# Message layer of a two-layer graph network: the summed messages stay in one PSUM bank, in (feature, column) order, and are rotated and scanned there

**Trace summary.** One profiled execution on the slowest core, in us unless ns is written; L12 is line 12 of the kernel. 1 busy time (PEld: TensorE's weight loads), 2 busy tenths in 40 slices (PEclk: granted clock), 3 DMA queues, 4 the chain that ended last, 5 costly groups with the idle time before them and its releaser, 6 DMA issues. The chain is left out here.

```text
span 5433.2 us, 36322 instructions
## 1 busy us (share of the span) xinstructions
PE 2326.1 (43%) x10405; PEld 1655.2 (30%) x10405; DVE 2682.9 (49%) x3111; ACT 822.0 (15%) x1332; POOL 3469.5 (64%) x3343
## 2 busy tenths in 40 slices
PE   0000000000000000013688777877877878888732
PEld 0000000000000000013455545654645555555522
DVE  6112222222221222334677767866857878677633
ACT  1000111101110111100122212221212222222100
POOL 6775766666656766462666656765747776677642
PEclk9999999999999999999899989988979999899865
DMA  3100111111110111011222212211212222222100
GB/s 80 21 18 22 26 23 30 24 28 25 30 24 18 34 24 30 22 22 22 42 45 46 48 37 44 52 42 38 51 34 46 48 45 49 44 45 48 40 19 13
DMA packets 179134, 190.03 MB, mean 35 GB/s; under 512 B 62610, under 2 KB 146213, under 8 KB 172583
## 3 DMA queue, kind: packets, MB, share of 16 engines
q1 hardware_dynamic: 72486, 134.98, 8.9%
q0 software_dynamic: 106624, 54.80, 7.0%
HBM read 126.92 MB, written 62.61 MB: 35 GB/s over the span
## 5 line engine op out<-in xcount | busy, mean ns | idle before, releaser
L523 POOL DMA_INDIRECT got<-x_d,idx x1568 | 1766.3, 1126 | 919.6 <-issue 510.4
L754 PE MATMUL ps_r<-wc,hid 128*128 128x256 f32 x3136 | 1025.5, 410 | 450.1 <-ACT hid L627 251.4
L696 PE MATMUL ps_r<-hot_j,hot_p 128*128 128x98 bf16 x1568 | 145.9, 282 | 2137.9 <-issue 1123.6
L842 DVE TENSOR_TENSOR hot_p<-ps_r,dst_p 128x2048 bf16<-128x2048 f32 x98 | 223.7, 2282 | 1646.3 <-remote 1438.1
L1236 DVE TENSOR_TENSOR prod<-ps_r,f_along 128x1024 f32<-128x1024 f32 x392 | 478.7, 1221 | 707.0 <-remote 530.5
L696 PEld LDWEIGHTS ps_r<-hot_j,hot_p 128*128 128x128 bf16 x1568 | 124.9, 141 | 2158.9 <-issue 1159.1
L754 PEld LDWEIGHTS ps_r<-wc,hid 128*128 128x128 f32 x3136 | 528.4, 205 | 641.5 <-issue 521.6
L756 PEld LDWEIGHTS ps_r<-wc,hid 128*128 128x128 f32 x3136 | 638.8, 204 | 138.5 <-issue 40.4
L756 PE MATMUL ps_r<-wc,hid 128*128 128x128 f32 x3136 | 642.6, 287 | 36.6 <-issue 36.2
L483 POOL DMA_INDIRECT got<-in_x_dram,idx_deep x448 | 441.3, 985 | 242.8 <-issue 136.3
L483 POOL DMA_INDIRECT f_across<-in_x_dram,idx_deep x448 | 428.6, 957 | 194.8 <-issue 143.7
(11 more groups left out here) (149 smaller groups left out, 2361.5 us busy)
## 6 DMA issues: line engine op xcount, KB each, us to landing
run_d<-runs_t SPq DMA_DIRECT2D x196, 256.0 KB
hid<-weight_t SPq DMA_DIRECT2D x98, 512.0 KB
got<-x_d,idx POOLq DMA_INDIRECT x1568
got<-in_x_dram,idx_deep POOLq DMA_INDIRECT x448
f_along<-in_x_dram,idx_deep POOLq DMA_INDIRECT x448
f_across<-in_x_dram,idx_deep POOLq DMA_INDIRECT x448
frame_d<-x_sb SPq DMA_DIRECT2D x7, 1008.0 KB
frame<-frame_d SPq DMA_DIRECT2D x98, 72.0 KB
```

Source lines behind the costliest of these rows:

```text
L523: pool.indirect_dma_start(got[k][:, t, :], None, x1_d, bass.IndirectOffsetOnAxis(ap=idx[k][:, t:t + 1], axis=0)).then_inc(got2_landed[k], 16)
L696: mm = pe.matmul(counts, hot_p[k][:, t, :], hot_j[k][:, t, :], start=(first and k == 0 and t == 0), stop=(last and k == 1 and t == T - 1), ...
L754: pe.matmul(ps_r[:, g % 2, t // 2, 256 * (t % 2):256 * (t % 2) + 256], h, wc[:, 0:256], start=True, stop=True)
L842: s.mark(dve.tensor_tensor(hot_p[k][:, :, :], spread(iota, 1, T), spread(dst_p[:, cut], 2, P), ALU.is_equal))
```

**Old kernel.**

- time, median of 3 (lowest to highest): 5480.21 us (5474.15 to 5501.86)
- profiled execution: its time, its span: 5434.98 us, 5433.2 us
- TensorE busy over the span: 2326.1 us (43%)
- VectorE busy: 2682.9 us (49%)
- ScalarE busy: 822.0 us (15%)
- GpSimd busy: 3469.5 us (64%)
- same, from 4000 to 4500 us (in layer 1): TensorE 398.21, VectorE 370.60, ScalarE 108.80, GpSimd 348.02 us of 500
- granted TensorE clock in that stretch: 0.92

**Reference program.**

```
def _L0_gnn_ref(hn, src, dst):                       # mean of the gathered rows over each destination node
    msgs = hn[src]
    sums = jax.ops.segment_sum(msgs, dst, num_segments=12500)
    deg = jax.ops.segment_sum(jnp.ones((dst.shape[0],)), dst, num_segments=12500)
    return jnp.where(deg[:, None] > 0, sums / jnp.maximum(deg[:, None], 1.0), 0.0)
...
# layer 1: 8 scalars and 8 vectors of 3 per node; R is a two-layer net of the edge's weight, Y its spherical harmonics
R = jax.nn.relu(abs_distances[:, None] @ w1 + b1) @ w2 + b2          # 200000 x 384
Y = spherical_harmonics(rel_vec)
Fj = features[src]
...
acc = acc + _NORM[i] * jnp.einsum('euv,ef,evi,ofi->euo', Rb[..., k], Yf, Fb, C)
...
out = out.at[dst].add(msg)
...
x = _layernorm(x + _L0_gnn_ref(x, src, dst), axis=-1)
x = _layernorm(x + _L1_gnn_ref(x, edge_weight, edge_attr_3, edge_index, w1, b1, w2, b2), axis=-1)
```

**Modification.** Each batch's messages are summed into a bank of their own (`terms2[k]`, k the batch's parity) in (feature, column) order: the matmuls of `add_halves` write their output at a stride of 16 elements. `turn_back` reads the vectors there, and `add_axes` writes the rotated vectors over them in the same bank. VectorE scans the bank, so both copies of ScalarE into `terms` are gone. The running sums carried from the batch before are no longer an extra column: VectorE adds them, times the mask `same`, to column 0 of the bank (`carry`) and waits for that before the scan, which is 512 instead of 544 wide. Layer 0 uses the same `carry` in place of a copy. In the TensorE program the first three matmuls of `add_halves` now stand ahead of `add_axes`.

```diff
@@ -51,7 +51,7 @@
...
-STEPS = {"layer0": 4, "layer1": 14}
+STEPS = {"layer0": 4, "layer1": 16}
@@ -132,9 +132,8 @@
...
         got = [sb(f"got{k}", [P, T, D]) for k in range(2)]
-        terms = [sb(f"terms{k}", [P, D, T + 1]) for k in range(2)]
-        masks = [sb(f"masks{k}", [P, D, T + 1]) for k in range(2)]
-        runs = [sb(f"runs{k}", [P, D, T + 1]) for k in range(2)]
+        masks = [sb(f"masks{k}", [P, D, T]) for k in range(2)]
+        runs = [sb(f"runs{k}", [P, D, T]) for k in range(2)]
         runs_t = [sb(f"runs_t{k}", [P, T, D]) for k in range(2)]
@@ -195,8 +194,8 @@
...
         iota = ps_r[:, 1, 1, 0:P]
-        terms0 = [ps_r[:, 0, 1:3, :].rearrange("p b x -> p (b x)")[:, 0:D * (T + 1)].rearrange("p (f t) -> p f t", t=T + 1),
-                  ps_m[:, :, :].rearrange("p b x -> p (b x)")[:, 0:D * (T + 1)].rearrange("p (f t) -> p f t", t=T + 1)]
+        terms0 = [bank.rearrange("p (f t) -> p f t", t=T) for bank in (ps_r[:, 0, 1, :], ps_m[:, 0, :])]
+        terms2 = [ps_m[:, k, :].rearrange("p (f t) -> p f t", t=T) for k in range(2)]
@@ -245,13 +244,10 @@
...
         summed = sem("summed")
-        m0_copied = sem("m0_copied")
         masks2_ready = sem("masks2_ready")
         back_ready = sem("back_ready")
-        rotated_out = sem("rotated_out")
         axes_summed = sem("axes_summed")
         frame_b_loaded = pair("frame_b_loaded")
-        carried = sem("carried")
         pos_ready = sem("pos_ready")
@@ -546,16 +542,16 @@
...
             def spread_masks(b, k, done):
-                act.copy(masks[k][:, :, 1:T + 1],
-                         spread(same[:, bass.ds(b * T, T)], 1, D)).then_inc(done, 1)
+                act.copy(masks[k][:, :, 1:T],
+                         spread(same[:, bass.ds(b * T + 1, T - 1)], 1, D)).then_inc(done, 1)
             def turn_runs(k, done):
-                act.copy(runs_t[k][:, :, :], runs[k][:, :, 1:T + 1].rearrange("p f t -> p t f")
+                act.copy(runs_t[k][:, :, :], runs[k][:, :, :].rearrange("p f t -> p t f")
                          ).then_inc(done, 1)
...
                 act.wait_ge(got1_landed[slot], landed)
-                act.copy(terms0[k][:, :, 1:T + 1], got_deep[slot].rearrange("p t f -> p f t")
+                act.copy(terms0[k][:, :, :], got_deep[slot].rearrange("p t f -> p f t")
                          ).then_inc(terms1_ready, 1)
@@ -596,24 +592,14 @@
...
-            def scalars_and_masks(b, k):
-                act.wait_ge(summed, b + 1)
+            def masks2(b, k):
                 if not isinstance(b, int) or b > 1:
                     act.wait_ge(scanned, BATCHES + b - 1)
-                act.copy(terms[k][:, 0:MUL, 1:T + 1],
-                         ps_m[:, 0, :].rearrange("p (t o) -> p o t", o=D)[:, 0:MUL, :]).then_inc(m0_copied, 1)
                 spread_masks(b, k, masks2_ready)
-            def vectors(b, k):
-                act.wait_ge(axes_summed, b + 1)
-                act.copy(terms[k][:, MUL:D, 1:T + 1].rearrange("p (u i) t -> p t i u", i=3),
-                         ps_m[:, 1, 0:T * 3 * MUL].rearrange("p (t i u) -> p t i u", i=3, u=MUL)
-                         ).then_inc(rotated_out, 1)
-
             def carry_and_turn(b, k):
...
                 act.wait_ge(scanned, BATCHES + b + 1)
-                act.copy(terms[1 - k][:, :, 0:1], runs[k][:, :, T:T + 1]).then_inc(carried, 1)
                 if not isinstance(b, int) or b > 1:
@@ -627,7 +613,7 @@
...
                     if not isinstance(b, int) or b > 1:
-                        scalars_and_masks(b - 2, k)
+                        masks2(b - 2, k)
                     act.wait_ge(got2_landed[k], 16 * T * (i + 1))
@@ -638,7 +624,6 @@
...
                     if not isinstance(b, int) or b > 1:
-                        vectors(b - 2, k)
                         carry_and_turn(b - 2, k)
@@ -647,8 +632,7 @@
...
             for b in (BATCHES - 2, BATCHES - 1):
-                scalars_and_masks(b, b % 2)
-                vectors(b, b % 2)
+                masks2(b, b % 2)
                 carry_and_turn(b, b % 2)
@@ -727,22 +711,19 @@
...
                     pe.wait_ge(halves_ready, GROUPS * (b + 1))
-                    if not isinstance(b, int) or b > 0:
-                        pe.wait_ge(back_ready, b)
-                        pe.wait_ge(m0_copied, b)
+                    if not isinstance(b, int) or b > 1:
+                        pe.wait_ge(scanned, BATCHES + b - 1)
                 for v in vs:
-                    mm = pe.matmul(ps_m[:, 0, :], ident[:, :], halves[k][:, v, :, :].rearrange("p t o -> p (t o)"),
+                    mm = pe.matmul(terms2[k].rearrange("p o t -> p t o"), ident[:, :], halves[k][:, v, :, :],
                                    start=(v == 0), stop=(v == MUL - 1))
...
-            def add_axes(b):
+            def add_axes(b, k):
                 pe.wait_ge(back_ready, b + 1)
-                if not isinstance(b, int) or b > 0:
-                    pe.wait_ge(rotated_out, b)
                 for a in range(3):
-                    mm = pe.matmul(ps_m[:, 1, 0:T * 3 * MUL], ident[:, :],
-                                   back[:, a].rearrange("p t i u -> p (t i u)"), start=(a == 0), stop=(a == 2))
+                    mm = pe.matmul(terms2[k][:, MUL:D, :].rearrange("p (u i) t -> p t i u", i=3), ident[:, :],
+                                   back[:, a], start=(a == 0), stop=(a == 2))
                 mm.then_inc(axes_summed, 1)
@@ -763,10 +744,10 @@
...
                     radial(b, k, 1)
-                    if not isinstance(b, int) or b > 1:
-                        add_axes(b - 2)
                     if not isinstance(b, int) or b > 0:
                         add_halves(b - 1, 1 - k, (0, 1, 2))
+                    if not isinstance(b, int) or b > 1:
+                        add_axes(b - 2, k)
                     radial(b, k, 2)
@@ -781,9 +762,9 @@
...
                 layer1(i)
-            add_axes(BATCHES - 2)
+            add_axes(BATCHES - 2, 0)
             add_halves(BATCHES - 1, 1, tuple(range(MUL)))
-            add_axes(BATCHES - 1)
+            add_axes(BATCHES - 1, 1)
@@ -952,7 +933,7 @@
...
             split_dst()
-            s.mark(dve.memset(runs[1][:, :, T:T + 1], 0.0))
+            s.mark(dve.memset(runs[1][:, :, T - 1:T], 0.0))
             for k in range(2):
@@ -1027,9 +1008,13 @@
...
-                s.mark(dve.tensor_copy(terms0[k][:, :, 0:1], runs[1 - k][:, :, T:T + 1]))
-                s.settle()
+                carry(b, k, terms0[k])
                 scan_terms(k, terms0[k])
+
+            def carry(b, k, added):
+                s.mark(dve.scalar_tensor_tensor(added[:, :, 0], runs[1 - k][:, :, T - 1], same[:, bass.ds(b * T, 1)],
+                                                added[:, :, 0], ALU.mult, ALU.add))
+                s.settle()
@@ -1153,13 +1138,12 @@
...
                 dve.wait_ge(scanned, BATCHES * (layer + 1))
-                dve.tensor_copy(tail[:, :], runs[1][:, :, T]).then_inc(tail_ready[layer], 1)
+                dve.tensor_copy(tail[:, :], runs[1][:, :, T - 1]).then_inc(tail_ready[layer], 1)
                 chunks()
...
             dve.wait_ge(tail_ready[0], 1)
-            s.mark(dve.memset(terms[0][:, :, 0:1], 0.0))
             dve.wait_ge(ngot_used[0], CHUNKS)
@@ -1170,14 +1154,13 @@
...
                 dve.wait_ge(summed, b + 1)
-                dve.wait_ge(m0_copied, b + 1)
                 if isinstance(b, int):
...
                     dve.wait_ge(axes_summed, b)
-                m = ps_m[:, 0, :].rearrange("p (t o) -> p t o", o=D)
+                m = terms2[k].rearrange("p o t -> p t o")
                 for a in range(3):
@@ -1197,12 +1180,12 @@
...
-                dve.wait_ge(rotated_out, b + 1)
+                dve.wait_ge(axes_summed, b + 1)
                 dve.wait_ge(masks2_ready, b + 1)
-                if not isinstance(b, int) or b > 0:
-                    dve.wait_ge(carried, b)
                 dve.wait_ge(runs_turned, BATCHES + b - 1)
-                scan_terms(k, terms[k][:, :, :])
+                dve.wait_ge(scanned, BATCHES + b)
+                carry(b, k, terms2[k])
+                scan_terms(k, terms2[k])
...
                 for k in range(2):
```

More of the change, by code:

```diff
@@ L1028, in scan @@
             def scan(b, k):
-                s.mark(dve.tensor_copy(terms0[k][:, :, 0:1], runs[1 - k][:, :, T:T + 1]))
+                carry(b, k, terms0[k])
+                scan_terms(k, terms0[k])
+            def carry(b, k, added):
+                s.mark(dve.scalar_tensor_tensor(added[:, :, 0], runs[1 - k][:, :, T - 1], same[:, bass.ds(b * T, 1)],
+                                                added[:, :, 0], ALU.mult, ALU.add))
                 s.settle()
-                scan_terms(k, terms0[k])
             def scan_terms(k, added):
```

**Effect.** Slower: a run takes 3.4% more time than it did.

| | before | after |
|---|---|---|
| time, median of 10 (lowest to highest) | 5476.61 us (5429.67 to 5523.05) | 5665.26 us (5619.89 to 5727.36) |
| ratio, 95% interval | | 1.0343 (1.0295 to 1.0391) |
| profiled execution: its time, its span | 5434.98, 5433.2 us | 5642.08, 5640.1 us |
| busy over the span: TensorE, VectorE, ScalarE, GpSimd | 2326.1, 2682.9, 822.0, 3469.5 us | 2354.5, 2703.1, 694.7, 3319.4 us |
| 4000 to 4500 us: the same four | 398.21, 370.60, 108.80, 348.02 us | 370.77, 337.49, 75.81, 277.67 us |

What follows compares the result with a forecast made beforehand. The prediction took a loop of waits in layer 1 to bind the kernel, with no engine alone in front. Loop growth of 8 us less 30 us regained on TensorE gave about -20 us: 5460 us, from 5385 to 5535.

Steps and rivals of the forecast that it cites:

- the carry costs about 0.3 us: VectorE ahead of the layer 1 scan: about 0.2 us for the carry and an estimated 0.1 us for waiting on it.
- the loop grows by 0.08 us a batch: Layer 1 scan, transposed copy, hidden layer, TensorE's next first group: 0.3 - 0.075 - 0.15 us, 8 us over 98 batches.
- TensorE gets work while VectorE rotates back: Layer 1, three sums ahead of the axes: about 30 us regained of TensorE's 42.1 us wait.
- VectorE paces and the strided reads cost 0.35 us a batch: VectorE's 0.22 us more costs 22 us, `turn_back` at 664 ns 34 us, nothing regained: 5536 us; slower had chance 0.26.
- TensorE's waits of 251.4 and 42.1 us: TensorE's waits before the change: 251.4 us for the hidden layer, 42.1 us for VectorE's rotated-back product.

**Why the prediction was wrong.**

**The main cause.** The forecast was 5460 us, from 5385 to 5535; the kernel took 5665.26 against 5476.61. The change put the carry of the running sums, an operation of 0.26 us on VectorE, ahead of the scan. TensorE's signals to VectorE then came late far more often. Moving the carry alone to VectorE in the kernel before took it from 5437.9 to 5668.6 us (ratio 1.0414, 1.0324 to 1.0504), as slow as the whole change; putting back only the carry, the scan and the copies that feed it in the kernel after gave 5437.05 us (0.9996, 0.9955 to 1.0037). So the loss comes from where the carry stands, and not from what the new layout costs.

What the traces show of the way: GpSimd issues the 16 gathers of a batch 1.25 us apart. Before, the scan began 0.07 us ahead of one of them and held it up (1.95 us each, in 85 of 98 batches); after, it begins 0.23 us behind the gather's start and never does (0.94 us, 83 batches). The matmuls of the fourth group are then shown done in the middle of the next gather, and often their signal reaches VectorE only when the last of the 16 has been issued. Call a stretch of over 4 us in which VectorE stands idle ahead of the fourth group's product a long wait; after, they last 10.4 us in the mean. There were 44 in those 83 batches after, against 13 in the 85 before, and none in the 24 batches of the two where no gather began within 0.6 us of the scan's start. It is the signal that is late: for 44 of the 46 long waits after, the trace records the semaphore's update just ahead of VectorE's start, 11.5 us in the mean behind the shown end of the matmuls. Without gathers, in either kernel, the trace has the updates of all 392 groups 0.01 to 0.02 us behind that end.

**Forecast: the carry costs about 0.3 us, the loop grows by 0.08 us a batch, 8 us in all.** The size was right: the scan begins 0.30 us after the start of the carry, and without gathers layer 1 took 12 us longer after than before (2029.8 against 2017.6 us from its first product to its last). The step that failed is what those tenths set off. The forecast added them to a loop of ScalarE, TensorE and VectorE and left GpSimd out of it, though GpSimd was busy beside all of it, 348 of 500 us. On that engine 0.3 us decided which of two operations came first, an order that the sum put at nothing. With gathers the same stretch of layer 1 grew by 222.8 us, from 2612.3 to 2835.1.

**Forecast: TensorE gets work while VectorE rotates back; about 30 of 42 us are regained.** The wait did go: TensorE's idle time ahead of the axes fell from 62.1 us in layer 1 (42.1 of it put down to the rotation) to 0.8. But this term was worth nothing that shows. Putting TensorE's old order back into the kernel after gave 5669.86 us (ratio to the kernel before 1.0387, 1.0316 to 1.0457). Without gathers the kernel after took 4826.01 us and the kernel before 4833.25, one run each, and layer 1 was no shorter there but the 12 us longer; the kernel after began it 25.8 us earlier (10.6 with gathers), for which the forecast had nothing and no run gives the reason.

**Forecast of the slower side: VectorE paces and the strided reads cost 0.35 us a batch, 5536 us.** Neither happened. The rotation back takes 547 ns at the new stride against 548, the identity matmuls with strided output 599 to 602 ns against 601 to 612, the scan from PSUM 1220 ns against 1279. So the rival that was named for the slower side was not the way it went, and 5665 us lay above its price.

**What a late signal costs beside the wait.** After the 8.59 us without a matmul that one long wait brought, TensorE ran at a granted clock of 0.50, its lower level of 1.2 GHz, from 4019.3 to 4023.3 us: a pair of 256-wide matmuls took 1.06 us there, and 0.60 at the upper level. The forecast had no term for this. Over 4000 to 4500 us the granted clock was 0.89 after and 0.92 before; how much of the loss this makes was not separated.

**What the profile before already told.** VectorE's largest wait in layer 1 was no named instruction but `remote`, 530.5 us in 95 waits, the longest 27.4. The forecast rested on TensorE's waits of 251.4 and 42.1 us and passed over this one. A wait of that kind was in the timeline before as well: the product that began at 4017.48 stands 4.74 us behind the shown end of its matmuls, with 3.29 us of idle time put down to `remote`. The change made such waits three times as frequent ahead of the fourth group (46 stretches of over 4 us against 14). The Trainium skill, in "Perfetto Trace Analysis", section "Tensor Engine Instruction (MATMUL, LD_WEIGHTS)", says that a matmul's end in the profile is an estimate and that its signal is pushed only after the write is acknowledged; these traces agree that the shown end is not the moment when the other engine may go on, with 8.57 us between the two in one batch (4067.55 and 4076.12). Without gathers they differ by 0.01 to 0.02 us, so it is not the estimate that is at fault.

**Ideas that fell on the way.** That reading PSUM in the scan was the cause: with the scan reading SBUF behind the carry the kernel took 5622.87 us (ratio 1.0285). That the signal is lost at one place within a gather: with TensorE's work in the kernel after lengthened by 0.44 us a batch, 29 of the 55 signals whose matmuls then ended about 0.9 us into a gather were still late. One idea held, that a late signal waits for gathers to end: with GpSimd pausing ahead of the eleventh gather of a batch until the fourth group's signal is there, the kernel after took 5255.11 us (ratio to the kernel before 0.9685, 0.9607 to 0.9763), 3% faster than the kernel that the change set out from. There were 48 long waits in it, but of 5.8 us in the mean in place of 10.4.

**What stays open.** Why a signal of TensorE stays out while gathers follow, and what decides, where the gather is not held up, between the half that come late and the half that do not: of 37 signals after whose matmuls ended 0.43 us into a gather 14 were late. Nor was it shown that the held-up gather itself protects the signal. In the kernel before with TensorE's signal 0.87 us later, and thus behind the held-up gather, 32 of 80 were late, which fits, but the time rose by only 41 us. The run with the carry moved also took an operation of 0.25 us off ScalarE; no run separates the two. And the scan reads PSUM after the change, which leaves a gather alone wherever the traces show it; a kernel with that alone, the carry still behind the scan, was not run, so it might have lost as much.

**What to carry to other kernels.**

Before moving a short operation on an engine, look in the timeline at what starts within a few tenths of a microsecond of it on the other engines, GpSimd above all: here 0.3 us, worth some 10 us by sums, went with a loss of 190 us. A wait whose releaser has long been done by the trace, or that is put down to `remote`, is a question to settle before a change is priced; taking the suspected engine's work out of both kernels (4826 and 4833 us) told within one run each that the chain itself had lost no more than 12 us of layer 1. Where signals wait for a train of gathers to end, it can be split: a wait of GpSimd's own inside it took the changed kernel from 3.4% above the kernel before to 3.1% below it (5255 us).

**What the runs showed of the hardware.**

- While GpSimd issued its 16 gathers, one every 1.25 us, a signal from TensorE could reach VectorE many microseconds after its matmuls were shown done (11.5 us in the mean for 44 of the 46 long waits ahead of the fourth group, by the recorded semaphore updates). ScalarE's signal of the hidden layer came 0.01 us after its operation in the same trace. Of the 69 stretches of over 4 us after, 43 ended when the batch's last gather had been issued. Without gathers there was none ahead of the fourth group, and TensorE's updates of all 392 groups stand 0.01 to 0.02 us behind the shown end of their matmuls.
- A gather that starts 0.07 us behind a scan with both inputs in SBUF takes 1.95 us in place of 0.94. One that starts 0.15 us ahead of the same scan takes 0.95, and the scan 1.29 us as against 1.28. An operation of VectorE that reads PSUM does not hold a gather up: before, 479 gathers began under a product that reads TensorE's output, and each took 0.94 to 0.96 us. The Trainium skill, in "SBUF — State Buffer", section "SBUF: two separate sides", says that a VectorE operation with two SBUF inputs and a GpSimd operation that reads SBUF share a port pair, that whichever starts first has it for the whole instruction, and that the other fully blocks. The traces agree where the scan comes first. Where the gather comes first they differ: the scan was not blocked for the 0.8 us that the gather had left, and the 218 `halve` operations before that began within a gather took 1.21 us, against 1.22 for the others.
- Matmuls that write PSUM at a stride of 16 elements, and VectorE operations that read it so, took the time of the plain ones (599 to 602 ns against 601 to 612; 547 against 548).
